# Routing of twelve batches placed in the masked attention's groups, and slot experts with stationary weights

### What does this kernel compute?

```python
# sparse attention: 16 heads of 16; per batch and head the 204 best-scored keys of 512 are kept
_, top_idx = top_k(routing_scores, 204)
w = softmax(where(keep, q @ k.T / 4, -1e30));  h = h + w @ v
# top-2 experts, on the normalised rows of h
g = softmax(layernorm(h) @ w_router)               # 16 experts
top_k_probs, ei = top_k(g, 2)                      # per token
pos = rank of the pair (token, choice) in its expert, first choices first
buf[ei, pos] = row, dropped where pos >= 64        # 64 slots per batch and expert
o = (silu(buf @ w_gate) * (buf @ w_fc)) @ w_proj   # per expert, 256 -> 128 -> 256
h = h + sum of the token's two o rows, weighted by top_k_probs
```

### Which lines change?

For batches 0 to 11 the whole routing (norm, router logits, softmax, top 2, ranks, slot numbers, scatter) runs inside the groups of masked attention: batch b's norm in group 4b + 5, its transposes at 4b + 7, logits at 4b + 8, counts at 4b + 12, scatters at 4b + 14 and 4b + 15. Normalising the rows, subtracting totals and adding places go to GpSimd there, copies of counts to ScalarE. On VectorE, the middle place of a group takes totals (group 4b + 13), the norm's statistics (4b + 5), slots (4b + 14) and the marks of the experts (4b + 12); the late place takes logits, softmax and the two largest (4b + 8 to 4b + 11). Read slots and weights are handed over in SBUF. In the expert stage only batches 12 to 15 are routed, from tiles -5 and 14 on in steps k: 0, 2 and 4 are the norms, 6 to 18 the rest. There the gate and up product has the weights stationary and the slot rows moving, so its output is already transposed: the transpose of the hidden rows and its copy go. Transposes of the slot rows run three tiles ahead, the product two.

```diff
 def masked_attention(nc, A, S, H, read_slot, weight):
+    def routed(G, when):
+        places = {("middle", 3): (("N0", 7),), ("late", 3): (("N1", 7),), ("late", 0): (("L", 8), ("C", 12))}
+        return [(key, (G - at) // NG) for key, at in places.get((when, G % NG), ()) if 0 <= G - at < ROUTED * NG]
...
-            for b in range(B):
-                norm.power(nc, pool, b)
+            for G in range(GROUPS):
+                ahead = 2 if G == 0 else G // NG + 3
+                if (G == 0 or G % NG == 3) and ahead < B:
+                    norm.power(nc, pool, ahead)
+                b = routing(G, 5)
+                if b is not None:
+                    route_norm.power(nc, pool, b)
+                    apply_routed(b)
+                b = routing(G, 13)
+                if b is not None:
+                    places(b)
+                b = routing(G, 14)
+                if b is not None:
...
+                    scatter(b, 0, 2)
+                b = routing(G, 15)
+                if b is not None:
+                    scatter(b, 2, TPB)
...
+            def turn_routed(key, b):
...
+                for t in range(TPB):
+                    mm = nc.tensor.transpose(bank(key, b)[:, t * P:(t + 1) * P], xs[:, b % 3, t, c * P:(c + 1) * P], ident[:, :])
...
+            def logits(b):
...
+                for t in range(TPB):
+                    for c in range(2):
+                        mm = nc.tensor.matmul(bank("L", b)[:, t * E2:(t + 1) * E2], xr_T[:, c, t * P:(t + 1) * P], wr[:, c, :],
+                                              start=c == 0, stop=c == 1)
...
+            def count(b):
...
+                nc.tensor.matmul(bank("C", b)[:, 0:P], strict_bf[:, :], marks, start=True, stop=True)
+                nc.tensor.matmul(bank("C", b)[:, P:2 * P], ones_bf[:, :], marks, start=True, stop=True).then_inc(work_full, 1)
...
                 for key, b in coming(G, MIDDLE):
                     project(key, b)
+                route(routed(G, "middle"))
                 pe.wait_ge(exp_done, 2 * G + 2)
                 if G + 2 < GROUPS:
                     pass1(G + 2, 1)
                 for key, b in coming(G, LATE):
                     project(key, b)
+                route(routed(G, "late"))
...
                 for key, b in coming(G, MIDDLE):
                     project(key, b)
+                route_middle(G)
                 if G + 2 < GROUPS:
                     maximum(G + 2, 1)
...
                 for key, b in coming(G, LATE):
                     project(key, b)
+                route_late(G)
...
+                b = routing(G, 10)
+                if b is not None:
+                    exps_routed(b)
                 exps(G, 1)
+                for key, b in routed(G, "middle"):
+                    copy_routed(key, b)
...
+                for key, b in routed(G, "late"):
+                    if key[0] == "N":
+                        copy_routed(key, b)
+                    elif key == "C":
+                        copy_counts(b)
...
 def top2_experts(nc, A, S, H, read_slot, weight, out):
+    FIRST = ROUTED // 2
+    STEPS = (-5, 14)
+    ADD_FROM = (29, 54, 66, 78, 90, 102, 116)
...
+            scatter(FIRST, 0, PT)
+            gather(0, 0, 2)
             norm.power(nc, pool, 2)
+            gather(0, 2, 4)
             norm.power(nc, pool, 3)
+            gather(0, 4, PT)
+            scatter(FIRST + 1, 0, PT)
             for j in range(1, PAIRS):
+                gather(j, 0, PT)
...
-                for c in range(2):
-                    mm = nc.tensor.matmul(pG[n % 2][:, 0:2 * I2], xT[:, n % 2, c, :], wgu[:, e, c, :], start=c == 0, stop=c == 1)
+                for w in range(2):
+                    for c in range(2):
+                        mm = nc.tensor.matmul(pG[n % 2][:, w * P:(w + 1) * P], wgu[:, e, c, w * I2:(w + 1) * I2], xT[:, n % 2, c, :],
+                                              start=c == 0, stop=c == 1)
...
             for n in range(N):
+                if n + 3 < N:
+                    turn(n + 3)
                 if n + 2 < N:
-                    turn(n + 2)
-                turn_h(n)
-                if n + 1 < N:
-                    gate_up(n + 1)
+                    gate_up(n + 2)
                 down(n)
...
-            for p in range(2):
-                for k in range(15):
-                    ahead(p, k)
+            for k in range(5):
+                ahead(FIRST, k)
             gated(0)
+            gated(1)
             for n in range(N):
+                if n + 2 < N:
+                    gated(n + 2)
+                for k in range(19):
+                    p = pair_at(n, k)
+                    if p is not None:
+                        ahead(p, k)
```

More of the change, by code:

```diff
@@ L1415, with masked_attention @@
 GROUPS = B * NG
-def masked_attention(nc, A, S, H):
+E2, I2, CAP = 16, 128, 64
+SLOT_ROWS = E2 * B * CAP
+PAIR_ROWS = E2 * 2 * CAP
+FAR = float(2 * SLOT_ROWS)
+ROUTED = 12
+def masked_attention(nc, A, S, H, read_slot, weight):
     GH = 4
@@ L1435, in coming, with routing @@
         return [(key, c) for key, c in events if c < B]
+    def routed(G, when):
+        places = {("middle", 3): (("N0", 7),), ("late", 3): (("N1", 7),), ("late", 0): (("L", 8), ("C", 12))}
+        return [(key, (G - at) // NG) for key, at in places.get((when, G % NG), ()) if 0 <= G - at < ROUTED * NG]
+    def routing(G, at):
+        b, g = divmod(G - at, NG)
+        return b if g == 0 and 0 <= b < ROUTED else None
     order = list(PRO)
@@ L1462, in masked_attention @@
         norm = Norm(m)
+        wr, e_iota, base = m.sb("wr", [P, 2, E2]), m.sb("e_iota", [P, E2]), m.sb("base", [P, TILES])
+        strict_bf, ones_bf = m.sb("strict_bf", [P, P], BF16), m.sb("ones_bf", [P, P], BF16)
+        xs, xr_T = m.sb("xs", [P, 3, TPB, D]), left_scores[:, 0, :, :]
+        lgs, probs, big = m.sb("lgs", [P, TPB, E2]), m.sb("probs", [P, TPB, E2]), m.sb("big", [P, TPB])
+        top, top_i = m.sb("top", [P, TPB, 8]), m.sb("top_i", [P, TPB, 8], U32)
+        idx, hot = m.sb("idx", [P, 2, TPB]), m.sb("hot", [P, 2, TPB, E2], BF16)
+        tot, run, flag = (m.sb(x, [P, E2, 2 * TPB]) for x in ("tot", "run", "flag"))
+        place = m.sb("place", [P, 2, TPB, E2])
+        pos, over, row, own_row = (m.sb(x, [P, 2, TPB]) for x in ("pos", "over", "row", "own_row"))
+        write_slot = m.sb("write_slot", [P, 2, ROUTED * TPB], I32)
+        route_norm = Norm(m, "r_")
         score, sums, gat = m.ps("score", [P, GH, T]), m.ps("sums", [P, T]), m.ps("gat", [P, T])
         work = [m.ps(f"work{k}", [P, T]) for k in range(2)]
-        zeroed = m.sem("zeroed")
+        zeroed, scattered = m.sem("zeroed"), m.sem("scattered")
+        names = ("flag_set", "bf_ready", "rx_ready", "centered", "rexp_done", "link_done", "hot_ready", "tot_ready", "run_ready", "placing", "placed",
+                 "slots_ready")
+        (flag_set, bf_ready, rx_ready, centered, rexp_done, link_done, hot_ready, tot_ready, run_ready, placing, placed,
+         slots_ready) = (m.sem("r_" + x) for x in names)
         names = ("loaded", "set_", "route_in", "found", "taken", "kept_ready", "kept_turned", "keptT_ready", "pos_full", "posp_ready",
@@ new lines, in places @@
+            def places(b):
+                pool.wait_ge(run_ready, b + 1)
+                nc.gpsimd.tensor_tensor(run[:, :, :], run[:, :, :], tot[:, :, :], ALU.subtract).then_inc(placing, 1)
+                wait_emptied(pool, "C", b)
+                pool.wait_ge(placing, b * 3 + 1)
+                for c in range(2):
+                    nc.gpsimd.tensor_tensor(place[:, c, :, :], place[:, c, :, :],
+                                            run[:, :, c * TPB:(c + 1) * TPB].rearrange("p e q -> p q e"), ALU.add).then_inc(placing, 1)
+                pool.wait_ge(placing, b * 3 + 3)
+                nc.gpsimd.tensor_tensor(place[:, :, :, :], place[:, :, :, :], hot[:, :, :, :], ALU.mult).then_inc(placed, 1)
@@ new lines, in scatter @@
+            def scatter(b, a, z):
+                pool.wait_ge(slots_ready, b + 1)
+                rows = (b // 2 + 1) * PAIR_ROWS
+                for t in range(a, z):
+                    for c in range(2):
+                        nc.gpsimd.indirect_dma_start(S["slots_x"][0:rows, :], bass.IndirectOffsetOnAxis(ap=write_slot[:, c, b * TPB + t:b * TPB + t + 1], axis=0),
+                                                     xs[:, b % 3, t, :], None, bounds_check=rows - 1, oob_is_err=False).then_inc(scattered, 16)
@@ L1507, in _ @@
+            pool.wait_ge(scattered, 32 * TPB * ROUTED)
         @block.tensor
@@ L1620, in rank, with route @@
                 for k in range(c + 1):
-                    mm = nc.tensor.matmul(out, (strict if k == c else ones)[:, :], keptT[:, k, g * P:(g + 1) * P], start=k == 0, stop=k == c)
+                    mm = nc.tensor.matmul(out, (strict if k == c else ones)[:, :], keptT[:, k, :], start=k == 0, stop=k == c)
                 return mm
+            def turn_routed(key, b):
```

(156 more changed lines are left out.)

251 lines of the change are left out of this document (116 added, 135 removed).

### What did one profiled run look like?

The page is one execution under the profiler, slowest core; times in us unless marked ns, Lnnn a source line. Parts: engine busy times, 40 slices in busy tenths (PEclk is TensorE's granted clock), DMA queues, the critical chain, the costliest instruction groups (busy, mean ns, idle before and its releaser), DMA issues. The chain is left out here.

```text
span 3714.9 us, 59218 instructions
## 1 busy us (share of the span) xinstructions
PE 3200.5 (86%) x21384; PEld 1846.5 (50%) x21389; DVE 1887.1 (51%) x3731; ACT 1404.8 (38%) x2194; POOL 1098.2 (30%) x1100
## 2 busy tenths in 40 slices
PE   6858999999979999798999955799999999657875
PEld 6533445444436655455666622444444444245664
DVE  2136777677644543111111166588877776334543
ACT  2224555555522214121222252244444444224453
POOL 0057777777610006100000071000000000046774
PEclk9978999999989999898999987699999998669997
DMA  0000000000004003525331126000000000114555
GB/s 19 27 0 1 1 1 1 1 1 1 1 14 143 1 1 125 187 100 179 113 106 53 41 86 216 1 1 1 1 1 1 1 1 1 71 49 134 174 181 164
DMA packets 139371, 204.68 MB, mean 55 GB/s; under 512 B 21000, under 2 KB 117479, under 8 KB 134490
## 3 DMA queue, kind: packets, MB, share of 16 engines
q1 hardware_dynamic: 87897, 114.36, 9.3%
q0 software_dynamic: 23040, 56.40, 4.8%
q10 hardware_dynamic: 28224, 30.95, 2.5%
HBM read 119.53 MB, written 92.84 MB: 57 GB/s over the span
## 5 line engine op out<-in xcount | busy, mean ns | idle before, releaser
L482 ACT ACTIVATE dif_prob<-dif_score 128x2048 f32<-128x2048 f32 (+1 forms) x192 | 306.3, 1595 | 308.6 <-PE dif_score L554 308.5
L442 POOL TENSOR_TENSOR dif_rr<-dif_ss,dif_rms_half_neg 128x16 f32<-128x16 f32 x128 | 386.4, 3019 | 10.0
L1880 ACT ACTIVATE ma_prob<-ma_score 102x2048 f32<-102x2048 f32 x128 | 240.5, 1879 | 317.6 <-PE ma_score L1592 317.6
L363 DVE RECIPROCAL dif_rden<-dif_den 128x512 f32<-128x512 f32 x64 | 214.7, 3355 | 201.0 <-PE dif_den L568 200.9
L722 DVE TENSOR_TENSOR ro_hs<-ro_gs,ro_pU 128x512 f32<-128x512 f32 x96 | 66.0, 687 | 451.4 <-ACT ro_gs L692 451.4
L1731 DVE TENSOR_REDUCE ma_qtok<-ma_score 128x8 f32<-128x1632 f32 x128 | 237.8, 1858 | 74.4 <-PE ma_score L1583 74.2
L450 POOL TENSOR_SCALAR_AFFINE_SELECT dif_prob<-dif_prob 128x512 f32<-128x512 f32 x256 | 183.2, 730 | 238.3 <-ACT dif_prob L482 238.3
L774 POOL TENSOR_TENSOR ma_var<-ma_mv,ma_eps 128x4 f32<-128x4 f32 x16 | 3.2, 199 | 774.6 <-DVE ma_mv L770 774.6
L568 PE MATMUL dif_o<-dif_prob,dif_v 128*32 128x512 f32 (+3 forms) x2048 | 195.1, 453 | 26.4 <-DVE dif_yh L365 21.8
L648 PE MATMUL ro_pG<-t_rows,ro_xT 128*128 x384 | 186.7, 609 | 27.1 <-DMA t_rows<-in_ro_gu_dram 27.1
L554 PE MATMUL dif_score<-dif_turned 16*128 16x512 f32 (+3 forms) x2048 | 194.2, 471 | 10.4 <-ACT dif_prob L482 8.0
(11 more groups left out here) (300 smaller groups left out, 6292.7 us busy)
## 6 DMA issues: line engine op xcount, KB each, us to landing
t_rows<-in_ro_gu_dram SPq DMA_DIRECT2D x32, 1024.0 KB, 5.2
t_rows<-in_ro_down_dram POOLq DMA_DIRECT2D x32, 512.0 KB, 4.4
scratch_slots_x<-ma_zeros SPq DMA_DIRECT2D x16, 1024.0 KB, 10.8
se_xt<-scratch_slots_x SPq DMA_DIRECT2D x128, 128.0 KB, 2.6
scratch_slots_y<-se_o SPq DMA_DIRECT2D x128, 128.0 KB, 2.3
scratch_sorted_x<-sh_zeros SPq DMA_DIRECT2D x12, 1024.0 KB, 10.7
scratch_sorted_y<-t_rows ACTq DMA_DIRECT2D x96, 128.0 KB, 1.7
t_rows<-scratch_sorted_x ACTq DMA_DIRECT2D x92, 128.0 KB, 2.1
```

What stands on the lines that cost most here:

```text
L363: nc.vector.reciprocal(rden[:, :], den[:, :]).then_inc(rden_ready, 1)
L442: nc.gpsimd.tensor_tensor(rr[:, c], ss[:, c], half_neg[:, :], ALU.pow).then_inc(rms_ready, 1)
L482: nc.scalar.activation(prob[:, s, :, 0:WIDTH[s]], score[:, :, 0:WIDTH[s]], ACT.Exp, scale=HD ** 0.5).then_inc(exp_done, 1)
L1880: nc.scalar.activation(prob[0:HALF_KEEP, kc, :, :], score[0:HALF_KEEP, :, :], ACT.Exp, scale=HD ** -0.5).then_inc(exp_done, 1)
```

### How long did it take before?

| | before |
|---|---|
| median time | 3707.66 us |
| profiled execution: its own time | 3716.47 us |
| profiled execution: span | 3714.9 us |
| mean granted TensorE clock | 0.926 of full speed |
| PE busy (share of the span) | 3200.5 us (86%) |
| VectorE busy | 1887.1 us (51%) |
| ScalarE busy | 1404.8 us (38%) |
| GpSimd busy | 1098.2 us (30%) |
| masked attention, groups 0 to 63 | about 2390 to 3232 us |
| expert stage, from its first transfers | 3232.3 us to the end |
| its first gate and up product in the chain | 3325.3 us |
| its last slot tile stored | about 3688 us |
| its last gather landed | 3709.9 us |

### What did the forecast say?

Masked attention was taken as bound by TensorE with room on VectorE, and TensorE as busy for 41 of 50 us in the tile loop; 55 - 73 - 62 + 15 = -65 us gave 3640 us, range 3580 to 3690.

### Did it help?

The kernel now needs 1.5% less time.

| | before | after |
|---|---|---|
| median time | 3706.64 us (4 runs, 3698.39 to 3718.06) | 3658.53 us (4 runs, 3642.45 to 3706.30) |
| ratio | | 0.9846, 95% interval 0.9823 to 0.9870 |
| profiled execution: its own time | 3716.47 us | 3642.45 us |
| profiled execution: span | 3714.9 us | 3640.8 us |
| mean granted TensorE clock | 0.926 | 0.923 |

The kernel is 1.5% faster, 57 us of 3707 by the ratio, which leaves the disturbed execution of 3706.30 us out. In the profiled executions the span falls by 74 us: the expert stage gives 172 us (482.6 to 310.2), and attention takes 98 us of them back. "Out" is ScalarE's copy of a tile's result, and a group of attention is counted by ScalarE's copy of its sums.

What follows compares the result with a forecast made beforehand.

Steps and rivals of the forecast that it cites:

- its two halves: Masked attention to take 55 us more, the expert stage to give 120 us.
- the pace of the tiles: Expert stage: with two tiles ahead and little routing left, 2.35 us a tile instead of 2.84, minus 62 us.
- The product: Expert stage, gate and up product: 8 passes of half the width at 0.2 us, 1.6 instead of 1.1 us a tile.
- The stretch before the first tile: Head of the expert stage: shrinks from 93 to about 20 us, since scattered rows already wait, minus 73 us.
- The stall by 16 scatters and 4 gathers: Expert stage: GpSimd's transfers ahead of the norm VectorE wants at step 16 cost about 15 us.
- 36 to 48 us of TensorE work: Masked attention: transposes, logit passes and counts of twelve batches, 3 to 4 us of TensorE a batch.
- 15 us where VectorE is full: Masked attention, groups 5 to 25: VectorE also runs the search for kept keys and fills up, plus 15 us.
- The way to the other side: Masked attention: late row maxima cost 55 groups 3 us each, tiles stay at 2.7 us, about 3796 us; slower 0.06.

### Why the prediction came out as it did

The kernel is 57 us faster by the ratio; 65 us were forecast, and the time of 3658.53 us lies in the range of 3580 to 3690. The sign was right, and that the sum came so near is in part luck: its two halves were both too small and nearly cancelled. Attention was to cost 55 us and cost 98, the expert stage was to give 120 us and gave 172.

**The main cause of the gain is that the routing of twelve batches left the expert stage, and with it GpSimd's queue.** Before the first slot tile this gave 55 us (79.6 to 25.0). For the pace of the tiles the forecast took TensorE, busy for 41 of 50 us, as what sets it, and the product's form as what would change it (2.84 to 2.35 us a tile). That step failed. Before, 16 tiles needed 16 scatters and 16 gathers of GpSimd, 1.0 us each and 0.3 us to issue, and two norms: 16 x 2 x 1.29 = 41 us and 2.6 us, 44 of the 47 us that 16 tiles took. With the routing of twelve batches moved into attention and the old product kept, the stage took 342 us instead of 483, the tiles 283.9 instead of 372.4, and a tile in its full stretch 1.88 us. With the new product alone, the routing left where it was, the tiles took 352.6 us. So the move gives 141 us of the 172, and the new product, with one transpose less and more tiles prepared ahead, the other 31 once the routing is out of the way. That it is the queue, and not other routing work that went along, is read from its share (239 of 260 us with issue time, where TensorE was busy for 82%); no run moved the scatters alone. "DMA: Bandwidth & Descriptors" of the Trainium skill, in "Issuing engine by pattern", gives indirect transfers to GpSimd; the trace agrees, all 256 of the stage stand in its queue.

**The product was sized wrongly.** The forecast gave its 8 passes of 128 columns 0.2 us each, 1.6 us, from transposes that run two at a time. In a full stream eight such passes take 0.89 us until the next work starts, 0.11 us each; in the rows of the loop the new product takes 1.07 us a tile and the old one 1.04 (66.3 us for 64 tiles). The stretch before the first tile was forecast to give 73 us and gave 55: its end at 3325 us was taken from the chain of waits, but in the kernel before the first tile was already out at 3311.9 us. The stall by 16 scatters and 4 gathers ahead of a norm was forecast at 15 us; taking the norm ahead of them made the tiles 20 us shorter.

**Attention paid in clock, which the forecast left out.** It counted 36 to 48 us of TensorE work for twelve batches and 15 us where VectorE is full. The first held: the transposes, logits and counts take 38 us of TensorE by the trace. With the clock kept up the groups are 46.0 us longer than before, so at most 8 us are left for the second. The other 54 us of the 100 by which the groups grew are half clock and the waits in front of it. Two things lower the clock. VectorE takes the routed batch's statistics ahead of a row maximum that TensorE waits for; TensorE idles for 1.5 to 1.9 us and then runs at 1.2 GHz for some microseconds. And behind the 16 narrow passes of the router logits the clock falls with no long idle time at all. With the statistics behind the maximum, 109 us at half clock became 68, the groups took 29 us less and the kernel 0.9771 of the time before (0.9846 without the edit). With the logits on 128 columns it was 37 us, 33 us less and 0.9770; with both, 12 us, 54.5 us less and 0.9695, somewhat under the sum of each alone (62 us). "TensorE: Matmul & The Clock Gate" of the Trainium skill, under "HAM oscillation — how this bites in real kernels", prices throttled time at half of it. The trace agrees: with both edits 97 us less at half clock went with 47 us less of TensorE's busy time and 7 us less of its idle time. The same page of the Trainium skill, under "Why this matters for your kernels", warns of idle gaps between bursts of matmuls; ahead of the logits TensorE waits for 0.34 us only, so here the measurement goes further than that rule.

**The way to the other side had the right mechanism and the wrong size.** It had VectorE's small operations delay the row maxima in 55 groups by 3 us. In the kernel after the statistics did so in one group of four, with idle times of 1.5 to 1.9 us, and no group lost 3 us to it by waiting alone.

What stays open is why the same attention code spends 109 us at half clock in two traces and 153 in a third; 31 of the 44 us more are two low stretches at other places, and no run separates that. Nor is it known why only some of the twelve logits and not all of them are followed by a low stretch.

### What carries over to other kernels?

Before moving work off an engine that looks busy, add up the queue of the engine that issues the transfers, issue gaps included: GpSimd looked 70% busy here and was occupied for 92% of the time. Work that is moved into a full TensorE stage costs its own time and, where it makes TensorE wait or feeds it narrow passes, the clock of what follows; look at the granted clock in fine slices, place small VectorE work behind what TensorE waits for, and widen narrow operands where a wider pass costs the same.

### What did the runs show of the hardware?

- A float32 pass with 128 stationary columns took 0.121 us with 16 columns moving (1.93 us for 16 passes) and 0.126 us with 128 (2.02 us); the weight loads were of the same 128 x 128 in both.
- Reading the 16 router columns eight times over as a moving operand, with nothing else changed but the copy that picks the first 16 columns of each result, took the time at half clock from 109 to 37 us and the kernel from 0.9846 to 0.9770 of the time before.
- Normalising rows of 128 x 256 on GpSimd took 1.22 us each (median of 48; up to 2.9), where VectorE takes 0.41 us for one; in attention TensorE never waited for it.
- With three quarters of the scatters gone and the tiles faster, the DMA engines became full in part of the tile loop: 325 GB/s at a share of 1.01 from 3520 to 3560 us, where the loop before moved 182 GB/s.
